# Layer 0's opening: where the norm scales are loaded, when ScalarE's table comes, who splits a weight, and a new order of stages

**Profile.** How to read it: one execution, slowest core, us unless ns; L and a number is a source line. 1 busy time by engine, 2 the same in 40 slices (tenths; PEclk the granted TensorE clock), 3 DMA queues, 4 the chain that set the end, 5 groups by cost and what they waited for, 6 DMA issues and landing times. The chain is left out here.

```text
span 1035.3 us, 27486 instructions; the slowest of 8 cores (1021.9 to 1035.3 us)
## 1 busy us (share of the span) xinstructions
PE 934.9 (90%) x9578; PEld 842.6 (81%) x9578; DVE 778.6 (75%) x2667; ACT 711.1 (69%) x2017; POOL 645.2 (62%) x623
## 2 busy tenths in 40 slices
PE   4589999998678999999999999999999998578997
PEld 3478888888657889999989999899989988467886
DVE  2788889897467888787778779987788654478764
ACT  2779999996355788777877887888768733275630
POOL 2456565654188877787698677886876610546531
PEclk9899999999889999999999999999999999789999
DMA  8013731312222223222342333423132231532100
GB/s 212 27 35 80 215 103 61 88 40 68 54 75 68 68 67 94 69 67 83 85 135 75 98 103 94 128 79 98 43 88 63 73 113 32 171 102 62 51 1 21
DMA packets 93004, 85.11 MB, mean 82 GB/s; under 512 B 10370, under 2 KB 85316, under 8 KB 91972
## 3 DMA queue, kind: packets, MB, share of 16 engines
q1 hardware_dynamic: 82836, 76.79, 25.8%
q10 hardware_dynamic: 9648, 5.51, 2.3%
q0 software_dynamic: 384, 1.05, 0.3%
HBM read 56.34 MB, written 14.43 MB: 68 GB/s over the span
## 5 line engine op out<-in xcount | busy, mean ns | idle before, releaser
L1398 POOL TENSOR_TENSOR b_sb_probs<-b_sb_probs,b_sb_r_sum 128x384 f32<-128x384 f32 x128 | 108.7, 871 | 98.4 <-DVE b_sb_r_sum L1676 98.4
L1505 ACT ACTIVATE b_sb_probs<-b_sb_probs,b_sb_neg_top 128x192 f32<-128x192 f32 x256 | 113.0, 443 | 7.0 <-DVE b_sb_neg_top L1645 6.7
L613 ACT ACTIVATE a_probs<-a_probs,a_neg_top 128x128 f32<-128x128 f32 x256 | 99.1, 396 | 7.9 <-DVE a_neg_top L778 7.8
L61 PE MATMUL psum<-b_sb_fT_lo,b_sb_w_hi 128*128 128x256 f32 x352 | 101.3, 288 | 0.0
L63 PE MATMUL psum<-b_sb_fT_hi,b_sb_w_hi 128*128 128x256 f32 x352 | 98.3, 279 | 0.0
L62 PE MATMUL psum<-b_sb_fT_hi,b_sb_w_lo 128*128 128x256 f32 x352 | 98.3, 279 | 0.0
L519 POOL TENSOR_TENSOR a_probs<-a_probs,a_r_sum 128x512 f32<-128x512 f32 x64 | 65.8, 1051 | 45.1 <-DVE a_r_sum L802 45.1
L61 PE MATMUL psum<-b_sb_w_lo,b_sb_hT_hi 128*128 128x512 f32 x192 | 81.4, 424 | 1.5 <-DVE b_sb_pT L1669 0.7
L1645 DVE CUSTOM_DVE_ANT_0 b_sb_probs<-psum,b_sb_mask 128x192 f32<-128x192 f32 x256 | 74.6, 353 | 5.5 <-PE psum L1843 4.9
L63 PE MATMUL psum<-b_sb_w_hi,b_sb_hT_hi 128*128 128x512 f32 x192 | 75.6, 394 | 0.0
L62 PE MATMUL psum<-b_sb_w_hi,b_sb_hT_lo 128*128 128x512 f32 x192 | 75.1, 391 | 0.0
(11 more groups left out here) (311 smaller groups left out, 3578.8 us busy)
## 6 DMA issues: line engine op xcount, KB each, us to landing
Y<-b_sb_y SPq DMA_DIRECT2D x64, 128.0 KB, 2.4
b_sb_kT<-b_sb_kT SPq DMA_DIRECT2D x31, 256.0 KB, 2.7
b_sb_rope_in<-b_rope SPq DMA_DIRECT2D x16, 256.0 KB, 3.6
b_sb_v_far<-b_sb_v_own SPq DMA_DIRECT2D x64, 64.0 KB, 2.0
b_sb_res<-Y SPq DMA_DIRECT2D x32, 128.0 KB, 3.6
b_sb_x_f<-Y SPq DMA_DIRECT2D x64, 64.0 KB, 2.1
b_sb_res_f<-Y SPq DMA_DIRECT2D x32, 128.0 KB, 2.7
b_sb_h_in<-Y ACTq DMA_DIRECT2D x60, 64.0 KB, 2.0
```

Of the source, the lines that this page charges most:

```text
L61: pe.matmul(out, w_hi, x_lo, start=first, stop=False)
L613: ins = act.activation(probs[b][:, h, :], probs[b][:, h, :], ACT.Exp, bias=neg_top[b][:, h:h + 1], scale=-1.0, accum_out=row_sum[b][:, h:h ...
L1398: pool.tensor_tensor(p, p, r, ALU.mult)\
L1505: ins = act.activation(probs[b][:, n // 2, :, n % 2, :], probs[b][:, n // 2, :, n % 2, :], ACT.Exp, bias=neg_top[b][:, n:n + 1], scale=-1. ...
```

**Timings so far.**

- median of 3 runs: 1037.29 us (1036.76 to 1126.34)
- the profiled execution's own time: 1037.11 us
- its span on the slowest core, core 4: 1035.3 us (all cores: 1021.9 to 1035.3)
- busy share of that span: PE 90%, PEld 81%, DVE 75%, ACT 69%, POOL 62%
- granted TensorE clock of core 4, mean: 0.970 of full speed
- 0 to 20 us, busy: PE 7.93, DVE 4.57, ACT 2.99, POOL 4.92 us, clock 1.00
- 20 to 60 us, busy: PE 25.72, DVE 28.02, ACT 24.52, POOL 15.62 us, clock 0.87
- 60 to 110 us, busy: PE 44.97, DVE 44.37, ACT 47.41, POOL 32.58 us, clock 0.97
- 110 to 160 us, busy: PE 47.34, DVE 41.77, ACT 45.73, POOL 30.59 us, clock 1.00
- 160 to 210 us, busy: PE 47.05, DVE 44.86, ACT 45.74, POOL 30.61 us, clock 1.00
- GpSimd, `a_probs` times `r_sum` (L519), 128x512: 1051 ns each, 64 of them

**Reference program.**

```python
# x: (2, 2048, 256) float32; four blocks, each x = x + block(_layernorm(x)); the change is in the first
def _L0_attn_ref(x, Wq, bq, Wk, bk, Wv, bv, Wo, bo, g1, b1, Wf1, bf1, Wf2, bf2, g2, b2):
    H, KVH, HD, WINDOW = 16, 4, 16, 64
    h = _layernorm(x, g1, b1)
    q = (h @ Wq + bq).reshape(Bt, Tt, H, HD).transpose(0, 2, 1, 3)
    ...                                  # k, v likewise, repeated over the groups
    q, k = (_rope(q), _rope(k))
    scores = jnp.einsum('bhqd,bhkd->bhqk', q, k) / jnp.sqrt(jnp.float32(HD))
    valid = (col <= row) & (row - col < WINDOW)
    attn = jax.nn.softmax(jnp.where(valid, scores, -1e9), axis=-1)
    out = jnp.einsum('bhqk,bhkd->bhqd', attn, v).transpose(0, 2, 1, 3).reshape(Bt, Tt, D)
    x = x + (out @ Wo + bo)
    h2 = _layernorm(x, g2, b2)
    ff = jax.nn.gelu(h2 @ Wf1 + bf1, approximate=False) @ Wf2 + bf2
    return x + ff

x = x + _L0_attn_ref(_layernorm(x, axis=-1), ...)
...                                      # L0_ffn (two layers), L1_attn, L1_ffn
```

**Change tried.** The transfer of `gb` goes from the third place on SyncE's queue to the first on ScalarE's. ScalarE gets one activation of one column (Exp, into a new tile `warm`) ahead of its wait for `gb`. The split `w2_lo` of the feed-forward weight leaves VectorE's `setup_f` for a new GpSimd stage with a semaphore of its own. All five lists of `ORDER_A` are new. Much of their difference is where a turn begins: unrolled, ScalarE does `turn_qk` of block 0 ahead of `setup_f` (it was behind), TensorE does `turn_qk` (0) ahead of `project` (1), VectorE `rope` (0) ahead of `turn_h` (1), GpSimd `moments` 0 ahead of 1 (it was 1, then 0), and the new `setup_f` of GpSimd stands between `rope` (0) and `moments` (0), `kmove` (0), `rope` (1) of the pairs next to it. On VectorE `setup_a` still comes ahead of the first two `moments`, in both lists.

```diff
@@ -210,26 +210,26 @@
 
 
 ORDER_A = {
-    "pe": [("out", 0, -1), ("out", 1, -1), ("turn_qk", 1, 0), ("setup_a", 0, 8), ("down", 0, -2), ("scores", 1, 0),
-           ("turn_h", 0, 1), ("down", 1, -2), ("turn_f", 0, -1), ("turn_p", 0, 0), ("turn_p2", 0, 0), ("project", 0, 1),
-           ("turn_h", 1, 1), ("values", 0, 0), ("up", 0, -1), ("up", 1, -1), ("turn_p", 1, 0), ("up", 2, -1),
-           ("turn_p2", 1, 0), ("up", 3, -1), ("project", 1, 1), ("turn_qk", 0, 1), ("values", 1, 0), ("scores", 0, 1)],
-    "act": [("turn_p2", 0, -1), ("scores2", 1, -1), ("rope", 0, 0), ("turn_h", 1, 0), ("gelu", 0, -2),
-            ("values", 0, -1), ("gelu", 1, -2), ("setup_f", 0, 0), ("turn_p2", 1, -1), ("gelu", 2, -2), ("gelu", 3, -2),
-            ("turn_qk", 0, 0), ("rope", 1, 0), ("values", 1, -1), ("scores", 0, 0), ("turn_qk", 1, 0),
+    "pe": [("scores", 1, 0), ("turn_h", 0, 1), ("down", 1, -2), ("turn_p", 0, 0), ("turn_f", 0, -1), ("turn_p2", 0, 0),
+           ("project", 0, 1), ("values", 0, 0), ("turn_h", 1, 1), ("up", 0, -1), ("turn_p", 1, 0), ("up", 1, -1),
+           ("up", 2, -1), ("turn_p2", 1, 0), ("up", 3, -1), ("turn_qk", 0, 1), ("project", 1, 1), ("setup_a", 0, 2),
+           ("values", 1, 0), ("scores", 0, 1), ("out", 0, 0), ("out", 1, 0), ("turn_qk", 1, 1), ("down", 0, -1)],
+    "act": [("turn_p2", 0, -1), ("scores2", 1, -1), ("rope", 0, 0), ("values", 0, -1), ("turn_h", 1, 0),
+            ("gelu", 0, -2), ("gelu", 1, -2), ("turn_p2", 1, -1), ("gelu", 2, -2), ("gelu", 3, -2), ("turn_qk", 0, 0),
+            ("setup_f", 0, 0), ("rope", 1, 0), ("values", 1, -1), ("scores", 0, 0), ("turn_qk", 1, 0),
             ("scores2", 0, 0), ("turn_h", 0, 1), ("scores", 1, 0), ("turn_f", 0, -1)],
-    "dve": [("setup_f", 0, 0), ("gelu", 0, -2), ("moments", 0, 1), ("turn_p", 1, -1), ("gelu", 1, -2),
-            ("moments", 1, 1), ("gelu", 2, -2), ("finish", 0, -3), ("gelu", 3, -2), ("rope", 1, 0), ("scores", 0, 0),
-            ("out", 0, -1), ("out", 1, -1), ("scores2", 0, 0), ("moments_f", 0, -1), ("norm", 0, 1), ("down", 0, -2),
-            ("norm_f", 0, -1), ("invert", 0, 0), ("scores", 1, 0), ("invert2", 0, 0), ("turn_h", 0, 1),
-            ("scores2", 1, 0), ("turn_p", 0, 0), ("norm", 1, 1), ("down", 1, -2), ("invert", 1, 0), ("turn_f", 0, -1),
-            ("shift", 0, -1), ("invert2", 1, 0), ("setup_a", 0, 2), ("turn_h", 1, 1), ("rope", 0, 1),
-            ("moments_y", 0, -2)],
-    "pool": [("moments_f", 0, -1), ("scale", 0, 0), ("scale2", 0, 0), ("scale", 1, 0), ("scale2", 1, 0), ("rope", 0, 1),
-             ("norm_f", 0, -1), ("moments_y", 0, -2), ("moments", 1, 2), ("kmove", 1, 0), ("rope", 1, 1),
-             ("kmove", 0, 1), ("with_bias", 1, 1), ("moments", 0, 2), ("with_bias", 0, 1)],
-    "sp": [("consts", 0, 39), ("vshift", 0, 0), ("vmove", 0, 0), ("load", 0, 2), ("load", 1, 2), ("vshift", 1, 0),
-           ("finish", 0, -3), ("vmove", 1, 0), ("moments_y", 0, -2), ("load_r", 0, 0), ("consts_f", 0, 18)],
+    "dve": [("norm", 0, 0), ("down", 0, -3), ("scores", 1, -1), ("norm_f", 0, -2), ("invert2", 0, -1), ("turn_h", 0, 0),
+            ("scores2", 1, -1), ("turn_p", 0, -1), ("norm", 1, 0), ("invert", 1, -1), ("turn_f", 0, -2),
+            ("down", 1, -3), ("shift", 0, -2), ("invert2", 1, -1), ("rope", 0, 0), ("turn_h", 1, 0),
+            ("moments_y", 0, -3), ("turn_p", 1, -1), ("setup_f", 0, 0), ("gelu", 0, -2), ("gelu", 1, -2),
+            ("moments", 0, 1), ("finish", 0, -3), ("setup_a", 0, 2), ("moments", 1, 1), ("gelu", 2, -2),
+            ("gelu", 3, -2), ("rope", 1, 0), ("scores", 0, 0), ("out", 0, -1), ("out", 1, -1), ("scores2", 0, 0),
+            ("moments_f", 0, -1), ("invert", 0, 0)],
+    "pool": [("scale2", 1, -1), ("rope", 0, 0), ("setup_f", 0, -1), ("moments_y", 0, -3), ("moments", 0, 1),
+             ("kmove", 0, 0), ("rope", 1, 0), ("with_bias", 1, 0), ("with_bias", 0, 0), ("moments_f", 0, -1),
+             ("scale", 0, 0), ("moments", 1, 1), ("kmove", 1, 0), ("scale2", 0, 0), ("scale", 1, 0), ("norm_f", 0, -1)],
+    "sp": [("finish", 0, -4), ("moments_y", 0, -3), ("vmove", 1, -1), ("vshift", 0, 0), ("consts", 0, 38),
+           ("load_r", 0, -1), ("consts_f", 0, 4), ("load", 0, 2), ("vshift", 1, 0), ("vmove", 0, 0), ("load", 1, 2)],
 }
 
 
@@ -253,6 +253,7 @@
         ident = sb("ident", [P, P])
         e0 = sb("e0", [P, P], F32R)
         ones = sb("ones", [P, P])
+        warm = sb("warm", [P, 1])
         zero = sb("zero", [1, D])
         gb = sb("gb", [P, 2, KC])
         gb_f = sb("gb_f", [P, 2, KC])
@@ -335,8 +336,8 @@
                                                      if name in jobs and (t == 0 or not name.startswith("setup"))
                                                      for job in jobs[name]])
 
-        line_stored, raw_in, ident_in, shift_in, other_in, shift_left, shifts_done, shifts_stored = (sem(f"a1_{n}") for n in (
-            "line_stored", "raw_in", "ident_in", "shift_in", "other_in", "shift_left", "shifts_done", "shifts_stored"))
+        line_stored, w2_split, raw_in, ident_in, shift_in, other_in, shift_left, shifts_done, shifts_stored = (sem(f"a1_{n}") for n in (
+            "line_stored", "w2_split", "raw_in", "ident_in", "shift_in", "other_in", "shift_left", "shifts_done", "shifts_stored"))
 
         def each(n):
             return [sem(f"a1_{n}{b}") for b in both]
@@ -365,7 +366,6 @@
         def _(sp):
             for b in both:
                 sp.dma_start(x_in[b][:], io["x0"][b * P:(b + 1) * P, :]).then_inc(x_loaded[b], 16)
-            sp.dma_start(gb[:], io["a_gb"]).then_inc(gb_in, 16)
 
             def raw_half(t, k):
 
@@ -525,6 +525,14 @@
             def scale2(t, b):
                 scaled(t, b, 1)
 
+            def setup_f(t, _):
+
+                if t > 0:
+                    return
+                pool.wait_ge(ffn_in, 80)
+                pool.wait_ge(f_hi_done, KC + 1)
+                pool.tensor_tensor(w2_lo[:], w2[:], w2_hi[:].bitcast(F32), ALU.subtract).then_inc(w2_split, 1)
+
             def moments_f(t, _):
 
                 pool.wait_ge(var_f_ready, t + 1)
@@ -548,15 +556,17 @@
                 pool.wait_ge(var_y_ready, t + 1)
                 pool.tensor_tensor(rstd_y[:], var_y[:], power[:], ALU.pow).then_inc(rstd_y_ready, 1)
 
-            in_turns(order["pool"], PAIRS, {"moments": moments, "with_bias": with_bias, "rope": rope_, "kmove": kmove, "scale": scale, "scale2": scale2,
+            in_turns(order["pool"], PAIRS, {"setup_f": setup_f, "moments": moments, "with_bias": with_bias, "rope": rope_, "kmove": kmove, "scale": scale, "scale2": scale2,
                                         "moments_f": moments_f, "norm_f": norm_f, "moments_y": moments_y})
 
         @block.scalar
         def _(act):
+            act.dma_start(gb[:], io["a_gb"]).then_inc(gb_in, 16)
             act.dma_start(ident[:], io["ident"]).then_inc(ident_in, 16)
             act.dma_start(wqkv[:], io["a_wqkv"]).then_inc(wqkv_in, 16)
             act.dma_start(bqkv[:], io["a_bqkv"].partition_broadcast(P)).then_inc(wqkv_in, 16)
             act.wait_ge(consts_ready, n_consts + 2)
+            act.activation(warm[:], ones[:, 0:1], ACT.Exp)
             act.wait_ge(gb_in, 16)
             for c in range(KC):
                 act.activation(shift_rows[:, c, :], ones[:], ACT.Copy, scale=gb[:, 1, c:c + 1]).then_inc(rows_ready, 1)
@@ -649,7 +659,8 @@
                     ring.wait_last_full(act, t, ("y", 1))
                     if t == 0:
                         act.wait_ge(f_bias_done, 1)
-                        act.wait_ge(f_split, KC + 1)
+                        act.wait_ge(f_split, KC)
+                        act.wait_ge(w2_split, 1)
                 ring.wait_full(act, t, ("u", m))
                 w = ring.out(t, ("u", m), 512)
                 for k in range(2):
@@ -698,8 +709,6 @@
                     dve.scalar_tensor_tensor(out=w1_lo[:, c, :], in0=w1[:, c, :], scalar=gb_f[:, 0, c:c + 1],
                                              in1=w1_hi[:, c, :].bitcast(F32), op0=ALU.mult, op1=ALU.subtract)\
                        .then_inc(f_split, 1)
-                dve.wait_ge(f_hi_done, KC + 1)
-                dve.tensor_tensor(w2_lo[:], w2[:], w2_hi[:].bitcast(F32), ALU.subtract).then_inc(f_split, 1)
 
             def shifted(n, by, to):
 
@@ -1021,7 +1030,7 @@
             def up(t, m):
 
                 if t == 0 and m == 0:
-                    pe.wait_ge(f_split, KC + 1)
+                    pe.wait_ge(f_split, KC)
                 if ring.apart(t, ("f", 0), ("u", m)):
                     ring.wait_drained(pe, t, ("f", 0))
                 ring.wait_bank(pe, t, ("u", m))
@@ -1034,6 +1043,8 @@
 
             def down(t, b):
 
+                if t == 0 and b == 0:
+                    pe.wait_ge(w2_split, 1)
                 ring.wait_bank(pe, t, ("y", b))
                 if t == PAIRS - 1 and b == 0:
                     keep_running(pe, ring.out(t, ("y", b), P), ident[:], FILL_A["down", 0])
```

**Forecast.** A chain of waits bounds the first 35 us; in steady pairs TensorE and ScalarE are nine tenths busy. 1037.3 - 1.9 (first pair) - 1 (steady pairs) = 1034.4 us, 8 times in 10 between 1028.0 and 1039.5.

**After the run.** New time over old: 1.0083, so slower.

The changed kernel takes 1045.56 us (median of 4 runs, 1042.9 to 1048.85), against 1037.32 us for the kernel before in the same comparison. The ratio is 1.0083, with a 95% interval of 1.0047 to 1.0119: slower by 8.2 us, where 1034.4 was forecast.

What follows compares the result with a forecast made beforehand.

Steps and rivals of the forecast that it cites:

- steady pairs: Pairs after the first: TensorE idles at most 3 of 50 us; swaps worth -3 to +5 us, taken as 1 gained.
- The slower end: Strongest way to slower: eight pairs each lose half a microsecond or more, GpSimd's 4.2 us split delaying the second pair; 1041 us.
- The opening: First 35 us: every core walks one chain of waits, so its loss comes off the end; scores 1.9 us earlier.
- The first scores: First pair, VectorE: scores arrive near 31.5 us instead of 33.42, behind its weight splits; a gain of 1.9 us.
- The weight copies: Opening, ScalarE: copies wait only for the bias row and start at 9.8 us instead of 11.47, a gain of 1.7.
- The filler: Opening, TensorE: 5.24 us of filler behind the setup product ends near 17.7 us, so first transposes come 2.6 us earlier.

**Why the prediction was wrong.**

The forecast was 1034.4 us and a gain; the kernel became 8.2 us slower (ratio 1.0083, 1.0047 to 1.0119).

**The main cause.** The new order puts GpSimd's two 128x512 residual adds beside VectorE's multiply-and-sum pieces, whose two inputs both lie in SBUF. A piece takes 0.41 us alone and 0.92 to 1.50 us beside a 128x512 operation of GpSimd. Four of them are now hit in the first such stage instead of two, and it lasts 6.3 us instead of 4.2. A softmax reciprocal stands right behind it, GpSimd's last products wait for that, and TensorE waits for the products; on four to six of the eight cores its clock then falls to the lower level (1.2 GHz) for part of the step. The step from the first pair to the second takes 28.3 us on the cores without that fall and 30.1 to 30.4 on those with it; it took 26.5 before. With this one entry of GpSimd's list put back in the changed kernel, the first layer ends at 275.7 us instead of 283.4; with this one entry moved in the kernel before, it ends at 282.1 instead of 273.9. That is 7.7 and 8.2 us, against the 9.5 us that the change costs there. The 9.5 are made up of 1.8 us gained by the new opening alone, 3.6 lost by the other new lists and 7.7 by this entry.

**How the pieces and the adds hinder each other.** The three longest pieces of the first stage are 0.84 to 1.09 us longer than the 0.41 of one alone. Over the eight cores before and after, every piece longer than 0.8 us, 152 in all, ends 0.28 to 0.29 us behind the end of a 128x512 instruction of GpSimd: it lasts until that one is done. The Trainium skill, "SBUF — State Buffer", section "SBUF: two separate sides", has a rule for this: a VectorE instruction with two SBUF inputs and a GpSimd instruction that reads SBUF contend for one shared pair of ports, and the second to start waits until the first is done. The trace agrees for the 128x512 operations (1.50 us is 0.41 and one wait of 1.09). It does not agree for small powers: in a kernel with the adds put back and four powers of two columns in the place they had left, 0.72 to 0.87 us each, these ran beside six pieces, which still took 0.41 us. The measurement decides: how long a GpSimd instruction lasts does not tell what it does to the piece. Whether it is its size or its kind (a power, not a sum or a product) was not separated.

**The step that failed** was "steady pairs": the new order was said to be worth between a loss of 3 and a gain of 5 us in all, taken as a gain of 1. Measured from pair 0 to the layer's end it was a loss of 10.8 us. It was priced for TensorE's idle time and for the softmax chain, as if the pairs were alike. Two things were wrong in it. The pairs are not alike: VectorE has 8 or 9 extra pieces in four places of the layer; the three steps with the first three places lost 7.9 us and the last part, with the fourth, 1.4, while the four ordinary steps lost 1.4 together. And GpSimd's list was read only for who waits for its results; nobody asked what its adds would run beside. They had moved by two entries. Both lists and both durations were there before the run.

**The slower end was named with the wrong cause.** It was put at 1041 us, from half a microsecond in each pair and the weight split on GpSimd. The split took 4.56 us (4.2 were estimated), and no cost of it shows: with the early scales, the early table and the split on GpSimd but the old order, the first layer ends at 272.1 us, 1.8 before the old kernel. The ordinary pairs lost 0.35 us each.

**The opening was right in size at its end and wrong on the way, so partly by luck.** The first scores were forecast 1.9 us earlier, and the median of the cores has them 1.7 earlier (33.0 to 31.3); on core 4, from which every number of the opening was read, they came 0.7 later. The weight copies were forecast 1.7 us earlier and came only 0.6 earlier (10.7 to 10.1), because they wait for the bias row: it was put 0.45 us later and landed 1.5 later (8.5 to 10.0 in the median). In the five traces with the norm scales ahead of it on ScalarE's queue its median landing is 9.8 to 10.5, in the two with them on SyncE's queue 8.5 and 9.0; within one execution it scatters by about 3 us between cores. Why it lands later was not tried. The filler, said to end behind the normalized rows, does so: these are ready 2.5 us earlier, and the first transposes come 1.4 earlier (19.8 to 18.4) instead of 2.6. (Its end was put near 17.7 us; its rows, 14.40 and 5.24 long, less the 1.7 give 17.9.)

**What the other swaps cost.** With only the adds put back, the changed kernel still ends its first layer 3.6 us after the kernel with the new opening and the old order (275.7 against 272.1): 1.1 in pair 0, 0.6 in the step into pair 6 and 1.4 behind pair 7. Behind pair 7 the adds and the pieces meet as well: the fourth stage of pieces takes 5.4 us with two long ones, and 4.4 with one wherever the lists of the other four engines are the old ones. Which list costs what was not tried.

**What to carry to other kernels.**

When a stage moves on GpSimd, look at what VectorE does in the same microseconds and at where its inputs lie: a large GpSimd operation beside two-input VectorE work out of SBUF made that work here more than three times as long (0.41 to 1.25 and 1.50 us), and it counts if a short result that others wait for, here a reciprocal, stands behind it. Look at TensorE's clock behind such a wait too: steps in which it fell were 0.7 to 2.1 us longer than the same steps without. Read a software pipeline turn by turn before pricing "the steady pair": the turns with extra work decide, and a mean over windows hides them. A transfer's landing read on one core is one draw: look at all cores before a term of the sum rests on it, and do not take a transfer put ahead of it to cost only its own issue (0.45 us forecast, 1.5 measured).

**What the runs showed of the hardware.**

VectorE's 128x256 multiply-and-sum out of two SBUF tiles takes 0.41 us alone, up to 1.54 us beside GpSimd's 128x512 products and adds, and 0.41 us beside GpSimd's powers of two columns. A piece that was held ends 0.28 to 0.29 us behind the GpSimd instruction. GpSimd pays as well: an add of 1.29 us took 1.47 in the changed kernel. So its occupancy alone does not say whether it will disturb VectorE. TensorE's granted clock fell to its lower level behind the late products on some cores of one execution (4 and 6 of 8) and stayed up on the others, with the same instructions.
